# A fused attention and feed-forward block: causal units in another order, one load and one multiply moved

## The chip, the cores and the metric

The kernel runs on one core of a Trainium2 chip. The metric is the device time of one execution in microseconds (us); lower is better. TensorE is called PE in the rows, VectorE DVE, ScalarE ACT, GpSimd POOL and SyncE SP; PEld is TensorE's loading of weights, SPq and the like are the sequencers.

## The reference

For x of shape (2, 2048, 256), a feed-forward half-step, a causal attention with 16 heads of 64 latent columns, and the feed-forward half-step again:

```python
x = x + 0.5 * ffn(layernorm(x));  x = x + attn(layernorm(x));  x = x + 0.5 * ffn(layernorm(x))
# attn
q = (x @ Wq + bq) by head;  k = (x @ Wk + bk) by head;  v = (x @ Wv + bv) by head
att = softmax(where(causal, (q @ Wc) . k * SCALE, -inf))
y = att @ v;  return y @ Wo + bo
```

## The kernel before

The batch has two rows of 2048 tokens, one after the other. For each, the feed-forward part and the projections leave q and k in DRAM (`qk_scratch`) and the values in SBUF (`slots`, one slot for each pair of heads). Then comes the loop over the 8 pairs of heads, written as 4 turns of two pairs (`par` 0 and 1), and after it the output projection and the second feed-forward part. The change lies in the loop over pairs, which runs 16 times in all.

In a pair, `ORDER` (L45) writes out by hand the order of the work. It has a string for each of the four chunks of 512 queries. A letter `f` is a unit of one block of 128 keys that lies wholly before the chunk: 2 heads x 512 queries. A digit is a unit on the diagonal: `0` is 512 queries wide, `1` 384, `2` 256 and `3` 128. `D` is a turn in which TensorE sums the accumulators over partitions (the softmax denominators) for two chunks. There are 40 units (28 of them 512 wide) and 2 D in a pair, so 42 turns. One unit goes through the engines like this:

- TensorE scores it (`score`, L561) into one of three PSUM tiles pa, pb, pd, by its turn (L566). It must wait until ScalarE has taken what the tile held three turns before (`ring_free`).
- ScalarE takes the exponential into one of five buffers `probs` (L837). It waits until the unit five before has been multiplied by the values and added up.
- For a digit, GpSimd zeroes the triangle above the diagonal (L925).
- TensorE multiplies it by the values (`value`, L579), and VectorE adds it to `acc` of the chunk (L1174). The first unit of a chunk is copied (L1167) or added jointly with the second (L1169). Each add waits for the add before.

TensorE works in groups of three turns: first the scores of the next group, then the values of this one (L665 to L683). ScalarE, GpSimd and VectorE go unit by unit in the order of `UNITS`.

The denominators of a pair go a long way. ScalarE copies the sums of a D (L759). SyncE sends them to DRAM (L351) and loads them back, spread out (L354). VectorE inverts them (L1145) after unit 16 of the next pair. SyncE stores them (L356) and loads them spread over the partitions into `rden` (L361). VectorE then multiplies y in `slots` by them in two halves (L1151), at the units in `SCALE_AT` (L71), which are `LAST[2]` = 23 and 26. The first D of a pair (`LATE`, turn 9) is for chunks 2 and 3 of the pair before, the second (`EARLY_SUMS`, turn 29) for chunks 0 and 1 of this one.

SyncE's queue in a pair is: wait until the values of the pair just done are used (L416), load q and k of a later pair (14 DMAs), load its values (L344), then `reciprocals` (L347 to L362).

Of the kernel before, what the change touches and what calls it, by code (L numbers as in the profile page):

```python
# [5 lines left out]
def macaron_block(nc, x, out, ffn_wr, ffn_wk, ffn_wv, mu_r, mu_k, wq, bq, wk_t, bk, wc_t, wv, bv, wo, bo,  # L6
# [22 lines left out]
    PAIRS = HEADS // 2  # L29
# [12 lines left out]
    MASKED = -3.0e38  # L42


    ORDER = ('0123', 'ffff0D123', 'ffffffff0123', 'ffffDffffffff0123')  # L45
    UNITS = []
    for c in range(NCH):
        before = iter(range(BPC * c))
        UNITS += [(c, next(before), 0, False) if i == "f" else (c, BPC * c + int(i), P * int(i), True) for i in ORDER[c].replace("D", "")]
    NU = len(UNITS)  # L50
    FIRST = [u for u in range(NU) if u == 0 or UNITS[u - 1][0] != UNITS[u][0]]
    LAST = [u for u in range(NU) if u == NU - 1 or UNITS[u + 1][0] != UNITS[u][0]]
# [5 lines left out]
    RING = 3  # L58


    TURNS = []
    for c, o in enumerate(ORDER):
        for i in o:
# [2 lines left out]
    NT = len(TURNS)  # L66
    LATE, EARLY_SUMS = [t for t in range(NT) if TURNS[t][0] == "sums"]
    TURN = [t for t in range(NT) if TURNS[t][0] == "unit"]
    EXPED = RING + 1
    GROUPS = NCH // 2  # L70
    SCALE_AT = (LAST[2], LAST[2] + 3)  # L71
    assert NU % NP_BUF == 0 and NT % GROUP == 0 and NT % RING == 0 and LATE >= GROUP

    ctx = ExitStack()
    with ctx:
# [194 lines left out]
        def wait_alone(eng, s, count):  # L270


            eng.wait_ge(s, count)
            eng.sem_inc(waited, 1)
# [17 lines left out]
        def _(sp):  # L292
# [31 lines left out]
            def part_rows(b, p, h, what, part):  # L324
                return qk_scratch[b, what, part, bass.ds(p * (2 * HD) + h * HD, HD), :]

            def load_pair(b, p, par):

                load_qk(b, p, par)
                load_values(p, par)  # L330

            def load_qk(b, p, par):
                q, k = qs[par][:].bitcast(fp32), ks[par][:].bitcast(fp32)
                for h in range(2):
                    for s, qp, kp in PRODUCTS:
                        rows = slice(h * HALF + AT[s], h * HALF + AT[s] + HD)
                        sp.dma_start(q[rows, :], part_rows(b, p, h, 0, qp)).then_inc(pair_loaded[par], 16)
                        sp.dma_start(k[rows, :], part_rows(b, p, h, 1, kp)).then_inc(pair_loaded[par], 16)
                    row = h * HALF + SHIFT_ROW
                    sp.dma_start(q[row:row + 1, :],  # L340
                                 shift_scratch[b, bass.ds(p * 2 + h, 1), :]).then_inc(pair_loaded[par], 16)

            def load_values(p, par):
                sp.dma_start(vb[par][:].rearrange("p a b -> p (a b)"),  # L344
                             slots[:, bass.ds(p, 1), :].rearrange("p o n -> p (o n)")).then_inc(values_loaded[par], 16)

            def reciprocals(n):  # L347

                for g in range(GROUPS):
                    sp.wait_ge(den_copied, n * GROUPS + (2 + g + 1))  # L350
                    sp.dma_start(den_scratch[g], den[0:P:32, g, :]).then_inc(den_sent, 16)  # L351
                sp.wait_ge(den_sent, n * (16 * GROUPS) + (16 * GROUPS + 48))
                spread = "g r (a c) -> (g r a) c"
                sp.dma_start(den_c[:], den_scratch.rearrange(spread, c=2 * T // P)).then_inc(den_back, 16)  # L354
                sp.wait_ge(rden_made, n + 1)
                sp.dma_start(rden_scratch.rearrange(spread, c=2 * T // P), rden_c[:]).then_inc(rden_sent, 16)  # L356
                wait_alone(sp, rden_sent, n * 16 + 16)
                wait_alone(sp, y_scaled, n * 2 + 2)
                for h in range(2):
                    src = rden_scratch.rearrange("g (c h) n -> h (g c) n", h=2)[h:h + 1]  # L360
                    sp.dma_start(rden[h * LAT:(h + 1) * LAT, :, :],  # L361
                                 src.to_broadcast([LAT, NCH, CH])).then_inc(rden_back, 16)  # L362
# [5 lines left out]
            with sp.Fori(0, BATCH) as b:  # L368
# [44 lines left out]
                with sp.Fori(0, PAIRS // 2) as pp:  # L413
                    for par in range(2):
                        n = b * PAIRS + pp * 2 + par
                        wait_alone(sp, valued, n * NU + (NU + NP_BUF))  # L416
                        with sp.If(pp < PAIRS // 2 - 1):
                            later = nc.s_assert_within(pp * 2 + (par + 2), 0, PAIRS - 1,
                                                       skip_runtime_bounds_check_because="the last turn is left out")
                            load_pair(b, later, par)  # L420
                        if par == 0:
                            with sp.Else():
                                sp.dma_start(w_o_low[:].bitcast(fp32), wo_scratch[1]).then_inc(wo_loaded, 16)
                        reciprocals(n)

                sp.dma_start(b_val[:], bv.to_broadcast([P, HEADS * LAT])).then_inc(b_val_loaded, 16)
                for i, low in enumerate((w_q_low, w_kc_low)):
# [3 lines left out]
                for c in range(NCH):  # L431
# [4 lines left out]
                    with sp.If(b < BATCH - 1):  # L436
                        row = nc.s_assert_within(b + 1, 0, BATCH - 1,
                                                 skip_runtime_bounds_check_because="the last row is left out")
# [6 lines left out]
        def _(pe):  # L445
# [103 lines left out]
            def ring_free(n, t):  # L549
                kind, i = TURNS[(t - RING) % NT]  # L550
                back = 1 if t < RING else 0
                if kind == "unit":
                    pe.wait_ge(exped, n * NU + (i - back * NU + EXPED + 1))
                else:
# [15 lines left out]
            def value(n, par, u):  # L570
# [5 lines left out]
                else:  # L576
                    pe.wait_ge(exped, n * NU + (u + EXPED + 1))
                for h in range(2):
# [35 lines left out]
            with pe.Fori(0, BATCH) as b:  # L614
# [72 lines left out]

                wait_alone(pe, exped, (b + 1) * (PAIRS * NU) + EXPED)
                for k, (first, end) in enumerate(O_PASSES):
# [22 lines left out]
        def _(act):  # L712
# [48 lines left out]
            for s in (xnt_copied, gate_ready, k_relu):  # L761
                act.sem_inc(s, 1)
            act.sem_inc(exped, EXPED)
            act.sem_inc(y_copied, 2)
# [92 lines left out]
        def _(pool):  # L857
# [34 lines left out]
            with pool.Fori(0, BATCH) as b:  # L892
# [24 lines left out]
                with pool.Fori(0, PAIRS // 2) as pp:  # L917
                    n0 = b * PAIRS + pp * 2
                    for par in range(2):
                        for u, (c, j, off, diag) in enumerate(UNITS):  # L920
                            if diag:
                                wait_alone(pool, exped, (n0 + par) * NU + (u + EXPED + 1))
                                tile = probs[u % NP_BUF][:, :, off:off + P]
# [18 lines left out]
        def _(dve):  # L942
# [112 lines left out]
            with dve.Fori(0, BATCH) as b:  # L1055
# [87 lines left out]
                def invert(n):  # L1143
                    dve.wait_ge(den_back, n * 16 + 16)
                    v.reciprocal(rden_c[:], den_c[:]).then_inc(rden_made, 1)  # L1145
# [9 lines left out]
                with dve.Fori(0, PAIRS // 2) as pp:  # L1155
                    n0 = b * PAIRS + pp * 2
                    for par in range(2):
                        n = n0 + par
                        for u, (c, j, off, diag) in enumerate(UNITS):
                            if diag:  # L1160
                                dve.wait_ge(masked, n * NDIAG + (DIAG[u] + 1))
                            else:
                                dve.wait_ge(exped, n * NU + (u + EXPED + 1))
                            if u in FIRST:
# [10 lines left out]
                            if u == 16:  # L1175
# [3 lines left out]
                                else:  # L1179
                                    invert(n0)  # L1180
                            if u in SCALE_AT:
                                half = SCALE_AT.index(u)
                                if par == 0:
# [88 lines left out]
```

## Time and profile before

| | us |
|---|---|
| median of 3 runs (lowest, highest) | 1274.04 (1273.04, 1278.92) |
| profiled execution, whole | 1276.99 |
| its span, first to last instruction | 1275.3 |
| PE busy | 1194.6 (94%) |
| DVE busy | 991.1 (78%) |
| ACT busy | 753.7 (59%) |
| POOL busy | 273.4 (21%) |

Matmuls are pipelined and their ends are modelled, so that a busy PE is not PE at its peak. The time that the table's shares average over has stages with different limits: in the loop over pairs all engines work at once, outside it other orders hold. The figures that matter are those of the loop. A pair takes about 48.2 us there.

### The profile page before, as it was taken

The page shows a single profiled execution, that of the slowest core. Times are in us where ns is not written, and L with a number is a line of the kernel's source. Part 1 is how long each engine was busy: PE and PEld are TensorE (multiplying, and loading weights), DVE is VectorE, ACT ScalarE, POOL GpSimd, SP SyncE. Part 2 cuts the span into 40 slices and gives each one's busy share as a digit, 9 for nine tenths or more (in the row PEclk, how much of TensorE's full clock was granted, in tenths as well). Part 3 has the DMA queues.
Part 4 walks back from the last instruction along what each step waited for, and adds up shares of the span by engine and source line. Part 5 has one row for each costly group of instructions (what it writes and reads, how often), then busy time and mean ns, then how long its engine had stood idle before and what let it go on. Part 6 is the DMA issues. An engine that isn't in the chain of part 4 may idle for free.

```text
span 1275.3 us, 21892 instructions
## 1 busy us (share of the span) xinstructions
PE 1194.6 (94%) x6356; PEld 629.0 (49%) x6356; DVE 991.1 (78%) x1265; ACT 753.7 (59%) x924; POOL 273.4 (21%) x363
## 2 busy tenths in 40 slices
PE   6999889999999999989999995999999999998997
PEld 5777523333333333379767772333333333333985
DVE  4876368889888888877878663888888888888774
ACT  3434157777777777751343422777777777776322
POOL 3141222232131131111011321131131222121110
PEclk9999889999999999989999997999999999998999
DMA  6044824264263261121220448063363353411201
GB/s 258 11 166 165 131 75 58 61 117 53 64 117 49 68 109 41 34 69 34 67 69 1 165 130 174 1 112 49 74 106 51 77 94 57 84 35 34 68 34 67
DMA packets 43590, 102.98 MB, mean 81 GB/s; under 512 B 10304, under 2 KB 18624, under 8 KB 36800
## 3 DMA queue, kind: packets, MB, share of 16 engines
q1 hardware_dynamic: 43520, 102.14, 35.3%
q8 instruction: 32, 0.52, 0.2%
q14 instruction: 38, 0.31, 0.1%
HBM read 59.92 MB, written 25.43 MB: 67 GB/s over the span
## 4 chain that ended last, share of the span: by engine, by line
PE 43%; DVE 24%; DMA 15%; issue 10%; ACT 3%; SPq 2%; POOL 1%; DVEq 1%; ACTq 0%; POOLq 0%
DVE acc L1174 17%; PE pc L579 10%; DMA rden<-rden_scratch 7%; PE pd L505 6%; DMA den_scratch<-den 6%; PE pd L493 3%; PE pc L702 3%; PE pc L479 3%; PE pb L470 3%; ACT probs L837 2%; PE pb L702 2%; PE pd L702 2%; PE pb L524 2%; DVE acc L1169 2%; PE pc L524 2%
## 5 line engine op out<-in xcount | busy, mean ns | idle before, releaser
L1174 DVE TENSOR_TENSOR acc<-acc,probs 128x1024 f32<-128x1024 f32 (+2 forms) x528 | 561.0, 1063 | 80.2 <-POOL probs L925 24.3
L579 PE MATMUL pc<-probs,vb 128*64 128x512 f32 (+3 forms) x2560 | 527.9, 547 | 2.2 <-DMA vb<-slots 1.3
L925 POOL TENSOR_SCALAR_AFFINE_SELECT probs<-probs 128x256 f32<-128x256 f32 x256 | 187.5, 743 | 635.6 <-ACT probs L837 635.2
L579 PEld LDWEIGHTS pc<-probs,vb 128*64 128x64 f32 x2560 | 163.3, 138 | 266.6 <-issue 231.5
L837 ACT ACTIVATE probs<-pa 128x1024 f32<-128x1024 f32 (+2 forms) x208 | 179.8, 865 | 165.9 <-PE pa L566 140.1
L837 ACT ACTIVATE probs<-pb 128x1024 f32<-128x1024 f32 (+1 forms) x224 | 213.0, 951 | 44.4 <-DVE acc L1174 33.0
L837 ACT ACTIVATE probs<-pd 128x1024 f32<-128x1024 f32 (+2 forms) x208 | 184.7, 888 | 32.7 <-DVE acc L1174 24.6
L566 PEld LDWEIGHTS pa<-qs,ks 49*128 49x128 f32 x416 | 39.4, 186 | 152.7 <-ACT probs L837 97.5
L566 PE MATMUL pb<-qs,ks 49*128 49x512 f32 (+1 forms) x448 | 91.7, 403 | 21.6 <-ACT probs L837 21.6
L566 PE MATMUL pa<-qs,ks 49*128 49x512 f32 (+2 forms) x416 | 96.3, 459 | 12.7 <-DMA qs<-shift_scratch 9.7
L566 PE MATMUL pd<-qs,ks 49*128 49x512 f32 (+2 forms) x416 | 87.1, 414 | 14.0 <-ACT probs L837 10.8
L721 ACT ACTIVATE xnt<-pa 128x1024 f32<-128x1024 f32 x16 | 16.4, 1024 | 87.0 <-PE pa L453 61.8
L1169 DVE TENSOR_TENSOR acc<-probs,probs 128x1024 f32<-128x1024 f32 x48 | 58.6, 1221 | 11.8 <-ACT probs L837 11.6
L566 PEld LDWEIGHTS pd<-qs,ks 49*128 49x128 f32 x416 | 40.2, 190 | 55.1 <-ACT probs L837 52.8
L972 DVE TENSOR_SCALAR xn<-x_sb,mv,rstd 128x256 f32<-128x256 f32 x96 | 33.2, 410 | 41.9 <-POOL rstd L885 41.9
L566 PEld LDWEIGHTS pb<-qs,ks 49*128 49x128 f32 x448 | 43.5, 191 | 37.9 <-ACT probs L837 37.7
L470 PE MATMUL pb<-rden,w_k 128*128 128x512 f32 x128 | 59.3, 607 | 1.0 <-DVE w_kc_low L1053 0.8
L493 PE MATMUL pd<-w_v,probs 128*128 128x256 f32 x256 | 59.6, 387 | 0.0
L479 PE MATMUL pc<-w_r,x_r 128*128 128x256 f32 x256 | 57.9, 379 | 0.0
L479 PEld LDWEIGHTS pc<-w_r,x_r 128*128 128x128 f32 x256 | 48.6, 190 | 13.4 <-issue 7.7
L1151 DVE TENSOR_TENSOR slots<-slots,rden 128x1024 f32 x28 | 34.2, 1223 | 25.7 <-DMA rden<-rden_scratch 25.7
L493 PEld LDWEIGHTS pd<-w_v,probs 128*128 128x128 f32 x256 | 48.8, 195 | 6.4
(139 smaller groups left out, 1467.4 us busy)
## 6 DMA issues: line engine op xcount, KB each, us to landing
vb<-slots SPq DMA_DIRECT2D x16, 1024.0 KB, 11.3
rden<-rden_scratch SPq DMA_DIRECT2D x32, 512.0 KB, 6.1
qs<-qk_scratch SPq DMA_DIRECT2D x96, 128.0 KB
ks<-qk_scratch SPq DMA_DIRECT2D x96, 128.0 KB
qk_scratch<-q_parts SPq DMA_DIRECT2D x8, 1024.0 KB, 4.2
qk_scratch<-k_parts SPq DMA_DIRECT2D x8, 1024.0 KB, 4.2
x_sb<-in_x SPq DMA_DIRECT2D x8, 512.0 KB, 3.6
out<-x_sb SPq DMA_DIRECT2D x8, 512.0 KB, 3.0
```

What stands on the lines that cost most here:

```text
L470: last = mm(pb[:, mt, :], w_k[:, kt, mt * P:(mt + 1) * P], x_k[c % 2][:, kt, :], start=kt == 0, stop=kt == KT - 1)
L479: last = mm(pc[:, i // 2, (i % 2) * C:(i % 2 + 1) * C], x_r[c % 2][:, kt, i * P:(i + 1) * P], w_r[:, kt, :], start=kt == 0, stop=kt == KT - 1)
L493: last = mm(pd[:, i // 2, (i % 2) * C:(i % 2 + 1) * C], kact[c % 2][:, kt, i * P:(i + 1) * P], w_v[:, kt, :], start=kt == 0, stop=kt == KT ...
L505: last = mm(banks[V_BANK[tile]], xs[c][:, kt, i * P:(i + 1) * P], ws[:, kt, half * CH:(half + 1) * CH], start=k == 0, stop=k == len(steps) ...
L524: last = mm(dst[:, mt, :], ws[:, kt, mt * P:(mt + 1) * P], xs[c][:, kt, :], start=k == 0, stop=k == len(steps) - 1)
L566: last = mm(scores[TURN[u] % RING][:, h, off:], ks[par][rows, j * P:(j + 1) * P], qs[par][rows, c * CH + off:(c + 1) * CH], start=True, st ...
L579: last = mm(pc[h * LAT:(h + 1) * LAT, c % 2, off:], vb[par][:, j, h * LAT:(h + 1) * LAT], probs[u % NP_BUF][:, h, off:], start=u in FIRST, ...
L702: last = mm(o_tile(blk), y, w[:, p, :], start=p == 0 and i == 0, stop=p == PAIRS - 1 and i == 2)
L837: A(probs[u % NP_BUF][:, :, off:], scores[t % RING][:, :, off:], ACT.Exp, scale=SCALE).then_inc(exped, 1)
L925: g.affine_select(out=tile, in_=tile, compare_op=ALU.is_ge, fill=0.0, base=0, pattern=[[0, 2], [1, P]], channel_multiplier=-1).then_inc(ma ...
L1169: v.tensor_tensor(acc[c][:], probs[(u - 1) % NP_BUF][:], probs[u % NP_BUF][:], ALU.add).then_inc(summed, 2)
L1174: v.tensor_tensor(a, a, probs[u % NP_BUF][:, :, off:], ALU.add).then_inc(summed, 1)
```

## The change

- `ORDER` has the narrow units spread among the wide ones of the same chunk, instead of at each chunk's end. The D are at turns 11 and 39 instead of 9 and 29. The number and the widths of the units stay.
- `EXPED`, the number that the semaphore `exped` is set ahead by at the start, is 5 instead of 4, so that its counts differ from those of other semaphores. Everyone who waits for it counts with it.
- `SCALE_AT` is (30, 33) instead of (23, 26).
- SyncE loads the values of the later pair behind `reciprocals` instead of ahead of it.

```diff
-    ORDER = ('0123', 'ffff0D123', 'ffffffff0123', 'ffffDffffffff0123')
+    ORDER = ('0213', 'f01f3ffD2', 'ff2ff01ff3ff', 'ffff3f0fff2ff1Dff')
-    EXPED = RING + 1
+    EXPED = RING + 2
-    SCALE_AT = (LAST[2], LAST[2] + 3)
+    SCALE_AT = (30, 33)
-            def load_pair(b, p, par):
-
-                load_qk(b, p, par)
-                load_values(p, par)
-
                         with sp.If(pp < PAIRS // 2 - 1):
                             later = nc.s_assert_within(pp * 2 + (par + 2), 0, PAIRS - 1,
                                                        skip_runtime_bounds_check_because="the last turn is left out")
-                            load_pair(b, later, par)
+                            load_qk(b, later, par)
                         if par == 0:
                             with sp.Else():
                                 sp.dma_start(w_o_low[:].bitcast(fp32), wo_scratch[1]).then_inc(wo_loaded, 16)
                         reciprocals(n)
+                        with sp.If(pp < PAIRS // 2 - 1):
+                            later = nc.s_assert_within(pp * 2 + (par + 2), 0, PAIRS - 1,
+                                                       skip_runtime_bounds_check_because="the last turn is left out")
+                            load_values(later, par)
```

## Rows read from the trace of the kernel before

**Rows 1.** The page: busy time of PE and DVE; the chain that ended last, by engine.

```profile
PE 1194.6 (94%) x6356; PEld 629.0 (49%) x6356; DVE 991.1 (78%) x1265; ACT 753.7 (59%) x924; POOL 273.4 (21%) x363
PE 43%; DVE 24%; DMA 15%; issue 10%; ACT 3%; SPq 2%; POOL 1%; DVEq 1%; ACTq 0%; POOLq 0%
```

**Rows 2.** Windows, one pair each: start:end, length, busy of PE, PEld, DVE, ACT, POOL.

```profile
354.00:402.40 48.40, 46.30 (x256) 16.68 (x256) 42.00 (x41) 36.77 (x47) 12.25 (x16) 1.00 0.42 77
450.66:498.90 48.24, 46.30 (x256) 16.67 (x256) 41.99 (x41) 36.72 (x46) 12.01 (x16) 1.00 0.44 77
```

**Rows 3.** Timeline of PE in a pair: start, duration, engine, line, out<-in [idle before].

```profile
450.66 0.33 PE L566 MATMUL pa<-qs,ks 49*128 49x128 f32 x2 [0.15 <-ACT probs L837]
451.78 0.51 PE L566 MATMUL pb<-qs,ks 49*128 49x512 f32 x2 [0.80 <-ACT probs L837]
452.75 0.51 PE L566 MATMUL pd<-qs,ks 49*128 49x512 f32 x2 [0.46 <-ACT probs L837]
...
478.93 1.07 PE L587 MATMUL pd<-acc,ones 128*32 128x512 f32 x8
479.93 2.15 PE L579 MATMUL pc<-probs,vb 128*64 128x128 f32 x12
482.01 0.50 PE L566 MATMUL pa<-qs,ks 49*128 49x512 f32 x2
...
482.91 1.94 PE L579 MATMUL pc<-probs,vb 128*64 128x512 f32 x8
...
485.92 2.80 PE L579 MATMUL pc<-probs,vb 128*64 128x512 f32 x12
488.65 0.50 PE L566 MATMUL pa<-qs,ks 49*128 49x512 f32 x2
```

**Rows 4.** Timeline of ACT in the last chunk of the same pair.

```profile
488.43 1.03 ACT L837 ACTIVATE probs<-pd 128x1024 f32<-128x1024 f32 x1 [0.30 <-DVE acc L1174]
```

**Rows 5.** Chain that ended last, 486 to 502: start, duration, what.

```profile
487.09 1.24 DVE acc L1174
...
488.42 1.24 DVE acc L1174
...
493.74 1.36 DVE acc L1174
...
495.19 1.25 DVE acc L1174
```

**Rows 6.** Timeline of DVE in the same pair: the reciprocal and the two multiplies.

```profile
471.36 0.35 DVE L1145 RECIPROCAL rden_c<-den_c 128x32 f32<-128x32 f32 x1 [0.59 <-DMA den_c<-den_scratch]
...
481.02 1.23 DVE L1151 TENSOR_TENSOR slots<-slots,rden 128x1024 f32 x1 [1.87 <-DMA rden<-rden_scratch]
482.16 1.22 DVE L1169 TENSOR_TENSOR acc<-probs,probs 128x1024 f32<-128x1024 f32 x1
...
484.63 1.22 DVE L1151 TENSOR_TENSOR slots<-slots,rden 128x1024 f32 x1
```

**Rows 7.** DVE's idle time ahead of L1151, and of L1145: us, times.

```profile
  DMA rden<-rden_scratch: 25.7, 14
...
  DMA den_c<-den_scratch: 8.4, 10
```

**Rows 8.** Waits of DVE, 450.66 to 498.9: total, times, longest.

```profile
DVE acc L1174 <- POOL probs L925: 1.2, 3, 0.4
DVE rden_c L1145 <- DMA den_c<-den_scratch: 0.6, 1, 0.6
DVE acc L1169 <- ACT probs L837: 0.5, 1, 0.5
```

**Rows 9.** Timeline of SP's queue: first with, then (from 499) without loads ahead.

```profile
457.90 0.57 SPq L344 DMA_DIRECT2D vb<-slots  x1
458.60 2.41 SPq L351 DMA_DIRECT2D den_scratch<-den  x2
469.52 0.36 SPq L354 DMA_DIRECT2D den_c<-den_scratch  x1
...
499.57 9.67 SPq L351 DMA_DIRECT2D den_scratch<-den  x2
510.42 0.32 SPq L354 DMA_DIRECT2D den_c<-den_scratch  x1
```

**Rows 10.** The page's DMA issues: size, median us to landing.

```profile
vb<-slots SPq DMA_DIRECT2D x16, 1024.0 KB, 11.3
```

**Rows 11.** Windows of DVE alone, from L1169 of chunk 2 to the pair's end.

```profile
176.11:208.39 32.28, 29.18 (x26) 1.00 0.01 1
465.56:501.77 36.21, 32.02 (x30) 1.00 0.24 64
```

**Rows 12.** Timeline of POOL: a mask beside VectorE's adds, and one between them.

```profile
497.09 0.94 POOL L925 TENSOR_SCALAR_AFFINE_SELECT probs<-probs 128x256 f32<-128x256 f32 x1 [0.40 <-ACT probs L837]
499.07 0.41 POOL L925 TENSOR_SCALAR_AFFINE_SELECT probs<-probs 128x256 f32<-128x256 f32 x1 [1.04 <-ACT probs L837]
```

**Rows 13.** Timeline of PE at the end of the last pair of a batch row.

```profile
548.96 1.94 PE L587 MATMUL pa<-acc,ones 128*32 128x512 f32 x8 [2.82 <-DVE acc L1174]
```

## The prediction, made before the changed kernel was built or run

> **What bounds the kernel now.** I read the page first. TensorE is busy 94% of the span, but the chain that ended last gives it 43% and VectorE 24% [rows 1], so "busy" alone does not name the limit. The change touches only the loop over pairs, so I read that loop next, in windows of one pair. A pair takes 48.2 to 48.4 us; PE is busy 46.3, DVE 42.0, ACT 36.7 and POOL 12 us of it [rows 2]. Two engines are close to the period, so I worked out what a pair would take if either never waited.
>
> TensorE: three scores of wide units start to end take 482.91 - 482.01 = 0.90 us, the values of three take 488.65 - 485.92 = 2.73 us [rows 3]. That is 1.21 us for a wide unit. A pair has 28 wide units and four each of 384, 256 and 128 columns, in columns as much as 34 wide ones: 41.1 us. The two D take 479.93 - 478.93 = 1.0 us each [rows 3]. With some 1 us for the narrow ones' fixed parts the floor is about 44.1 us.
>
> VectorE: the wide adds of the last chunk start 488.42 - 487.09 = 1.33 us apart [rows 5], since each waits for the one before. Three chunk starts have no add of their own and one is a copy of about 0.7 us, so 30 wide equivalents remain: 39.9 + 0.7. The two multiplies cost 482.16 - 481.02 = 1.14 us each [rows 6], the reciprocal 0.3: together 43.2, and with the fixed part of twelve narrow adds about 43.9 us.
>
> So both floors are 44, and the period is 48.2. The 4 us between are waits, and they change sides within a pair. In the last chunk VectorE is late: ACT waits for the adds, 0.30 us at each wide unit [rows 4]. TensorE pays at the start of the next pair, where it waits 0.15, 0.80 and 0.46 = 1.41 us for exponentials [rows 3]. In the first chunks VectorE has caught up and is idle itself, 1.2 us for masks and 0.5 for an exponential [rows 8]. Between the two it stands for the reciprocals' round trip: 0.59 us before the inversion and 1.87 us before the first multiply [rows 6]. VectorE's queue is in order, so all later adds stand behind that, then ACT for buffers, then TensorE. Over the kernel these are 8.4 us in 10 waits and 25.7 us in 14 [rows 7].
>
> **The change part by part.**
>
> *The multiply at units 30 and 33.* `rden` lands about 9.7 us after the inversion starts (481.02 - 471.36) [rows 6], whatever is loaded. Six or seven more adds at 1.33 us put the multiply 8 to 9 us later than now, so the 1.87 us wait goes whole. What is the stretch worth? The first pair of a batch row has no inversion, no multiply and no wait of that kind: from the joint add of chunk 2 to the end of the pair it takes 32.28 us against 36.21 [rows 11]. The difference is 3.93 us. VectorE is spared there 1.87 + 0.59 + 2 x 1.14 + 0.27 = 5.0 us, so 79% of what VectorE is spared reaches the period. 25.7 x 0.79 = -20.3 us. The bounds are nothing (the multiplies fall where VectorE is latest) and the full 25.7.
>
> *The values' load behind the reciprocals.* It takes a transfer of 1 MB that needs 11.3 us [rows 10] from in front of the small denominators' DMAs. These are done at 469.52, some 9 us after the second is issued. In the last pair of the row, where q, k and values are not loaded, the second is issued at about 509.2 - 0.5 = 508.7 and done at 510.42: 1.7 us [rows 9]. The 14 DMAs of q and k stay in front, so I take 4 us in place of 9. Against that, D moves two turns back, some 2.5 us. The net is 2.5 us earlier, more than the 0.59 us wait: the 8.4 us go, x 0.79 = -6 us (bounds: -8.4, and +30 by the rival below). Who waits behind the moved load? On SP only the next pair's L416, 25 us later. TensorE needs these values in the pair after: issued at about 475 and landed by 486 to 494, used from about 502. That slack of 8 us or more hides it; without that cover each us late would cost a us.
>
> *The order.* Work does not change on any engine. TensorE's wait of 1.41 us comes where values of narrow units (1, 2, 3) last too short to cover three exponentials and where VectorE's lateness comes out. In the new order no group of three turns has less than 1024 columns of values, against 768 now. But VectorE's floor is there too, so I credit only what it is idle at masks and exponentials, 1.7 us [rows 8], and of that less than a third: 0.5 us x 15 = -7.5 us. Bounds: 0 and -21 us (1.41 x 15).
>
> *Masks among wide adds.* A mask takes 0.41 us in a gap and 0.94 us beside an add, and an add beside one takes 1.36 instead of 1.24 us, and the next starts 495.19 - 493.74 = 1.45 instead of 1.33 us later, +0.12 [rows 5, 12]. Some of the 16 masks of a pair now fall where VectorE is idle; spread out, fewer will. I take +0.3 us a pair, +4.5 us (bounds 0 and the slower rival below).
>
> The Trainium skill speaks against this part: SBUF — State Buffer, "Who interferes with whom", says that a VectorE instruction with two SBUF inputs contends with a GpSimd instruction that reads SBUF, and that the second to issue fully blocks. By that rule a mask that starts in the 0.10 us gap would hold the next add for 0.31 us; the row shows 0.12 us for one such add.
>
> *The ends.* The last two units of a row are now wide. TensorE already waits 2.82 us for VectorE there [rows 13], and each wide add is longer than the narrow one it replaces by up to 0.9 us: +1 us x 2 rows = +2. The count `exped` set higher by one costs nothing: it is one increment at the start. The joint add of chunk 1 now needs a mask; it lies where VectorE has time (bounds 0 and 0.5 us a pair, inside the range).
>
> *Sum:* -20.3 - 6 - 7.5 + 4.5 + 2 = -27.3 us, 1.7 us a pair, which leaves a period of 46.5, above both floors. The profiled execution took 1276.99 us (span 1275.3, 1.7 around it) and becomes 1249.7. The median of the runs is 1274.04, 2.95 below it: 1246.7, rounded to 1247.
>
> **The rivals.**
>
> 1. *The balance pays in full.* All waits go (25.7 + 8.4 us) and about half of TensorE's 21: -45 us, 1229. For it: the floors of 44 allow up to -59. Against: two engines at the same floor with few buffers never both keep busy.
>
> 2. *VectorE stays late in the last chunk.* The multiplies (2.3 us) now fall at units 30 and 33, with D only at turn 39; nothing relieves VectorE between. ACT goes on waiting and the wait comes out at TensorE, as now. Half of the gain of the multiply and nothing from the order: -12 us, 1262.
>
> 3. *The round trip gets longer than the way to unit 16.* If q and k alone keep the DMA queue as long as now (9 us), D 2.5 us later makes the inversion wait 3.1 us in place of 0.59. That is +2.5 us x 12 = +30 us, and nothing is left of the gain: about 1272 to 1277. The last pair's 1.7 us speaks against it.
>
> 4. *Slower: the masks block VectorE.* Place: each digit among wide adds. If every mask holds the next add for 0.31 us instead of 0.12, and 16 x 16 masks do so, it costs up to 256 x 0.31 = 79 us; less the 1.1 us or so a pair already paid, +62 us, so about 1247 - 4 + 62 = 1305. It decides against the change from some 0.23 us a mask on (27 us of gain over 256 masks is 0.11 on top of 0.12). The one add in the row speaks against it, and that VectorE when late finds its masks done.
>
> The change does what it says: nothing in it is left to chance but the arrival of data.
>
> **How the numbers follow.** Forecast (gain of 18 to 38 us): 0.62. Rival 1: 0.12. Rival 2 (8 to 18 us): 0.14. Rival 3: 0.06. Rival 4: 0.06. The range takes the forecast, rival 1 and most of rival 2: 1229 to 1264. A measurement of this kernel can tell some 0.5%, 6.4 us, from no change. Faster: 0.62 + 0.12 + 0.14 = 0.88; same 0.06; slower 0.06.
>
> **What would show it.** Right: no idle time ahead of L1151 and about none ahead of L1145; a period of 46 to 47 us; TensorE's idle at the start of a pair below 1 us; DVE's busy time in a pair up by under 1 us. Wrong: L1145 waiting 2 us or more (rival 3); ACT still waiting 0.3 us at each wide unit before units 33 to 39 and TensorE idle behind it (rival 2); the mean of the 128x1024 adds above 1.3 us, or DVE idle for masks more than now (rival 4); any wait of L579 for the values' load.

## The result and the profile after

| | before | after |
|---|---|---|
| median of the runs, us | 1273.54 | 1226.14 |
| ratio to before, 95% interval | | 0.9607 (0.9577 to 0.9637) |
| span of the profiled execution, us | 1275.3 | 1224.3 |
| PE busy, us | 1194.6 | 1164.5 |
| DVE busy, us | 991.1 | 984.9 |

The gain is 47 us; 27 had been forecast, and 1226 lies under the low end of the range, 1229. (The quotient of the two medians is 0.9628, within the interval.) PE is busy 30 us less although its work is the same, so what counts as busy is not work alone. Lines of the changed kernel stand one to five lower than in the kernel before (L1151 is now L1150, L1145 L1144, L925 L924, L566 L565, L579 L578).

The page of the changed kernel, its busy times and its chain by engine, to be held against [rows 1]:

```profile
PE 1164.5 (95%) x6356; PEld 623.8 (51%) x6356; DVE 984.9 (80%) x1265; ACT 745.5 (61%) x924; POOL 321.1 (26%) x363
PE 64%; DVE 15%; issue 12%; POOL 3%; DMA 3%; ACT 2%; DVEq 1%; POOLq 0%; ACTq 0%; SPq 0%
```

DMA fell from 15% of the chain to 3%: the round trip of the reciprocals is off it. Windows of single pairs (columns as in [rows 2]) give the period:

```profile
388.81:434.24 45.43, 45.15 (x260) 16.74 (x260) 41.59 (x42) 36.08 (x46) 16.23 (x18) 1.00 0.46 84
434.24:479.34 45.10, 44.30 (x256) 16.27 (x252) 41.44 (x42) 36.08 (x46) 14.89 (x16) 1.00 0.46 82
```

A pair takes 45.1 us instead of 48.2: 3.1 us in each, and some more in the second pair of each batch row. The rest of the kernel kept its time. POOL alone is busier, 15 to 16 us against 12. VectorE's multiplies and the inversion, from the answers on their lines and the timeline of the same pair:

```profile
L1150 DVE TENSOR_TENSOR slots<-slots,rden x28: 1217/1218/1435, 240.0 to 1116.2; 128x1024 f32 x28
its engine sat idle before it (us, times) until:
who waited for it (us, times):
```
```profile
  DMA den_c<-den_scratch: 4.5, 5
```
```profile
450.46 0.35 DVE L1144 RECIPROCAL rden_c<-den_c 128x32 f32<-128x32 f32 x1
466.19 1.22 DVE L1150 TENSOR_TENSOR slots<-slots,rden 128x1024 f32 x1
471.13 1.22 DVE L1150 TENSOR_TENSOR slots<-slots,rden 128x1024 f32 x1
```

Nothing is listed under "sat idle before it": the 25.7 us of [rows 7] are gone, and of the 8.4 us 4.5 are left. The first multiply comes 15.7 us after the inversion. TensorE at the start of a pair, where it had waited 1.41 us [rows 3]:

```profile
477.74 0.33 PE L565 MATMUL pa<-qs,ks 49*128 49x128 f32 x2
477.90 0.44 PE L565 MATMUL pb<-qs,ks 49*128 49x512 f32 x2
478.19 0.40 PE L565 MATMUL pd<-qs,ks 49*128 49x512 f32 x2
478.51 1.88 PE L578 MATMUL pc<-probs,vb 128*64 128x512 f32 x8
480.55 0.87 PE L578 MATMUL pc<-probs,vb 128*64 128x384 f32 x4 [0.16 <-POOL probs L924]
```

The three scores follow each other at once; 0.16 us remain, and they are for a mask. The chain within this pair shows who sets the time now: TensorE without a break from 436.9 to 463.3, then these pieces, then VectorE until 475.8, and ScalarE and a mask at the end:

```profile
463.38 0.47 ACT probs L836
...
464.02 1.00 POOL probs L924
...
467.33 1.23 DVE acc L1173
...
472.27 0.90 DVE acc L1173
```

So the limit changes hands within a pair: TensorE in the first chunks, VectorE in the last, where the multiplies are.

### The profile page after: what moved, and what is told of

Same layout as the page of the kernel before. It is cut to its first block, busy times and chain, and to the rows that moved or that the text cites. A ratio compares the mean times of both kernels' runs of the same rounds, so it can differ in the third digit from the quotient of the medians.

```text
span 1224.3 us, 21934 instructions
## 1 busy us (share of the span) xinstructions
PE 1164.5 (95%) x6356; PEld 623.8 (51%) x6356; DVE 984.9 (80%) x1265; ACT 745.5 (61%) x924; POOL 321.1 (26%) x363
## 4 chain that ended last, share of the span: by engine, by line
PE 64%; DVE 15%; issue 12%; POOL 3%; DMA 3%; ACT 2%; DVEq 1%; POOLq 0%; ACTq 0%; SPq 0%
PE pc L578 25%; DVE acc L1173 9%; PE pd L504 6%; PE pa L565 4%; PE pd L492 3%; PE pc L478 3%; PE pb L469 3%; PE pc L701 2%; PE pb L565 2%; PE pd L565 2%; ACT probs L836 2%; PE pb L523 2%; POOL probs L924 2%; PE pc L523 2%; PE pb L701 2%
## 5 line engine op out<-in xcount | busy, mean ns | idle before, releaser
L1173 DVE TENSOR_TENSOR acc<-acc,probs 128x1024 f32<-128x1024 f32 (+3 forms) x528 | 554.2, 1050 | 74.9 <-POOL probs L924 25.0
L578 PE MATMUL pc<-probs,vb 128*64 128x512 f32 (+3 forms) x2560 | 526.8, 543 | 4.0 <-DMA vb<-slots 1.5
L924 POOL TENSOR_SCALAR_AFFINE_SELECT probs<-probs 128x256 f32<-128x256 f32 x256 | 235.1, 924 | 532.2 <-ACT probs L836 529.6
L578 PEld LDWEIGHTS pc<-probs,vb 128*64 128x64 f32 x2560 | 161.9, 138 | 275.2 <-issue 217.6
L836 ACT ACTIVATE probs<-pa 128x1024 f32<-128x1024 f32 (+3 forms) x208 | 186.3, 895 | 154.1 <-PE pa L565 142.7
L836 ACT ACTIVATE probs<-pb 128x1024 f32<-128x1024 f32 (+2 forms) x224 | 208.3, 930 | 27.5 <-DVE acc L1173 25.2
L836 ACT ACTIVATE probs<-pd 128x1024 f32<-128x1024 f32 (+3 forms) x208 | 181.1, 871 | 9.6 <-PE pc L578 4.5
L565 PEld LDWEIGHTS pa<-qs,ks 49*128 49x128 f32 x416 | 39.2, 185 | 152.1 <-ACT probs L836 104.2
L565 PE MATMUL pa<-qs,ks 49*128 49x512 f32 (+3 forms) x416 | 97.2, 464 | 11.3 <-DMA qs<-shift_scratch 10.1
L565 PE MATMUL pb<-qs,ks 49*128 49x512 f32 (+2 forms) x448 | 88.2, 387 | 12.1 <-ACT probs L836 11.9
L565 PE MATMUL pd<-qs,ks 49*128 49x512 f32 (+3 forms) x416 | 77.1, 365 | 4.1 <-ACT probs L836 4.1
L720 ACT ACTIVATE xnt<-pa 128x1024 f32<-128x1024 f32 x16 | 16.4, 1026 | 86.2 <-PE pa L452 61.8
L882 POOL TENSOR_SCALAR rstd<-mv 128x4 f32<-128x4 f32 x24 | 5.5, 230 | 207.4 <-DVE mv L962 207.4
L565 PEld LDWEIGHTS pb<-qs,ks 49*128 49x128 f32 x448 | 43.4, 189 | 27.4 <-issue 14.0
L730 ACT ACTIVATE probs<-pb 128x1024 f32<-128x1024 f32 x16 | 16.4, 1024 | 55.7 <-PE pb L469 55.7
```

The lines of the kernel that those rows point to most:

```text
L565: last = mm(scores[TURN[u] % RING][:, h, off:], ks[par][rows, j * P:(j + 1) * P], qs[par][rows, c * CH + off:(c + 1) * CH], start=True, st ...
L578: last = mm(pc[h * LAT:(h + 1) * LAT, c % 2, off:], vb[par][:, j, h * LAT:(h + 1) * LAT], probs[u % NP_BUF][:, h, off:], start=u in FIRST, ...
L836: A(probs[u % NP_BUF][:, :, off:], scores[t % RING][:, :, off:], ACT.Exp, scale=SCALE).then_inc(exped, 1)
L924: g.affine_select(out=tile, in_=tile, compare_op=ALU.is_ge, fill=0.0, base=0, pattern=[[0, 2], [1, P]], channel_multiplier=-1).then_inc(ma ...
L1173: v.tensor_tensor(a, a, probs[u % NP_BUF][:, :, off:], ALU.add).then_inc(summed, 1)
```

## The experiments

Six runs have one or two of the three parts; with the changed kernel they make the full table. Each ratio is to the kernel before, run on the same chip.

| multiply later | new order | values behind | median, us | ratio (95% interval) |
|---|---|---|---|---|
| yes | | | 1258.77 | 0.9872 (0.9846 to 0.9899) |
| | yes | | 1283.17 | 1.0074 (1.0046 to 1.0103) |
| | | yes | 1278.51 | 1.0031 (1.0013 to 1.0049) |
| yes | yes | | 1246.13 | 0.9784 (0.9757 to 0.9811) |
| yes | | yes | 1247.52 | 0.9793 (0.9768 to 0.9819) |
| | yes | yes | 1263.88 | 0.989 (0.9861 to 0.9918) |
| yes | yes | yes | 1226.14 | 0.9607 (0.9577 to 0.9637) |

**Only the multiply later.**

```diff
-    SCALE_AT = (LAST[2], LAST[2] + 3)
+    SCALE_AT = (30, 33)
```

> The kernel before with SCALE_AT (30, 33) and nothing else. Theory A (the wait of VectorE for the reciprocals was the greater part): the 1.9 us wait in 14 pairs goes and most of it reaches the period, -20 us, about 1253. Theory B (the order of the units is the greater part, since TensorE starves at the narrow units whatever VectorE does): VectorE is late in the last chunk anyway, the wait turns into waits of ScalarE and TensorE there, -5 to -12 us, about 1262 to 1268.

Measured: 1258.77, -16 us, between the two. The wait before L1151 is gone, but VectorE's wait before the inversion grew from 8.4 us [rows 7] to

```profile
  DMA den_c<-den_scratch: 13.2, 9
```

In a faster loop VectorE is ready to invert sooner, and the small transfers have not become faster.

**Only the order.**

```diff
-    ORDER = ('0123', 'ffff0D123', 'ffffffff0123', 'ffffDffffffff0123')
+    ORDER = ('0213', 'f01f3ffD2', 'ff2ff01ff3ff', 'ffff3f0fff2ff1Dff')
-    EXPED = RING + 1
+    EXPED = RING + 2
```

> The kernel before with the new ORDER (and the count that goes with it) and nothing else; multiplies stay at units 23 and 26, values load ahead. Theory A: only VectorE's idle time at masks is won, -8 to -15 us, about 1262. Theory B: TensorE no longer starves at the pair's start, -25 us or more, about 1248 or below, though the multiply still waits 1.9 us for its data.

Measured: 1283.17, 9 us slower. Neither theory had that. VectorE's waits say why:

```profile
DVE rden_c L1145 <- DMA den_c<-den_scratch: 44.3, 13, 4.2
...
DVE slots L1151 <- DMA rden<-rden_scratch: 18.7, 13, 1.9
```

63 us of waiting for the reciprocals' way, against 34 before. The 3.4 us in each of 13 waits are near the 3.1 us of the prediction's third rival, but the cause is another. The rival had the sum at turn 11 start the way later. The timelines show the way unchanged and VectorE there sooner. First SyncE's first load of q and VectorE's copy in the kernel before, then the same with the new order:

```profile
450.95 0.35 SPq L337 DMA_DIRECT2D qs<-qk_scratch  x1
...
453.55 0.91 DVE L1167 COPY acc<-probs 128x1024 f32<-128x1024 f32 x1
```
```profile
457.80 0.35 SPq L337 DMA_DIRECT2D qs<-qk_scratch  x1
...
457.83 0.89 DVE L1167 COPY acc<-probs 128x1024 f32<-128x1024 f32 x1
...
476.18 0.36 SPq L354 DMA_DIRECT2D den_c<-den_scratch  x1
...
477.90 0.35 DVE L1145 RECIPROCAL rden_c<-den_c 128x32 f32<-128x32 f32 x1 [3.71 <-DMA den_c<-den_scratch]
```

The small load is issued 18.4 us after the first load of q (476.18 - 457.80), and was so before: 18.6 us (469.52 [rows 9] - 450.95). But VectorE no longer ends a pair late: its copy comes 0.03 us after SyncE's first load instead of 2.6. It is ready to invert after 16.4 us instead of 19.8.

**Order and multiply, without the load's move.** In the changed kernel `load_values` goes back ahead of `reciprocals`, in effect:

```diff
-                            load_qk(b, later, par)
+                            load_pair(b, later, par)
...
-                            load_values(later, par)
```

> The changed kernel with the values' load ahead of the reciprocals as before. If the load's place matters, the inversion waits for the denominators 2 us or more in each pair and the time lies 10 us or more above 1226. If not (both theories allow it), it is within 3 us of 1226.

Measured: 1246.13. By the ratios the load's move is worth 0.9784 - 0.9607 = 1.8%, some 22 us. The wait before the inversion in this run, 1.9 us in each of 13:

```profile
DVE rden_c L1145 <- DMA den_c<-den_scratch: 24.4, 13, 3.9
```

**The old order with the other two parts.** The diff is that of the order run, backwards, on the changed kernel.

> The changed kernel with the old ORDER: multiply later and values' load behind, order as before. Theory A: 20 + 6 of the 47 us are there, about 1247. Theory B: about 1258 or above; TensorE still idle 1 us or more at the start of each pair.

Measured: 1247.52, as theory A had it; the wait before the inversion is 0.2 us in one place. The move of the load is worth 11 us here (1258.77 to 1247.52), though only 13 us of waiting were there to be had. The new order on top is worth 0.9793 - 0.9607 = 1.9%, 24 us, where I had credited 7.5.

**Only the values behind.** The diff is the last part of the change alone.

> The kernel before with the values' load behind the reciprocals and nothing else. The inversion's wait (8.4 us over the kernel) goes, and the wait before the first multiply stays at 1.9 us a pair, since that transfer takes its 9.7 us from the inversion on: -4 to -8 us, about 1268. If the load's place were worth something by itself (less traffic beside the q and k loads), the gain is above 12 us.

Measured: 1278.51, 0.3% slower. From the answers on L1144 and L1150, then a pair's inversion and multiply:

```profile
  DMA den_c<-den_scratch: 0.2, 1
```
```profile
  DMA rden<-rden_scratch: 20.2, 9
  ACT slots L753: 12.6, 5
```
```profile
471.69 0.34 DVE L1144 RECIPROCAL rden_c<-den_c 128x32 f32<-128x32 f32 x1
...
482.11 1.23 DVE L1150 TENSOR_TENSOR slots<-slots,rden 128x1024 f32 x1 [2.29 <-DMA rden<-rden_scratch]
```

The first wait went, as expected, and came back in the second: 32.8 us against 25.7. (The profile puts five of these waits down to ScalarE's copy of y. By the count that the multiply waits for, the copies of the pair before, it had long been done; all 14 are waits for `rden`.) The multiply comes 10.4 us after the inversion instead of 9.7 [rows 6]. The new neighbour of `rden`'s transfer is the 1 MB load, issued right behind it. In the last pair of a batch row no load is issued behind, and there the time is 9.7 us again (9.6 in the second row), against 10.3 to 11.1 us in the 12 others:

```profile
521.28 0.35 DVE L1144 RECIPROCAL rden_c<-den_c 128x32 f32<-128x32 f32 x1
...
531.01 1.23 DVE L1150 TENSOR_TENSOR slots<-slots,rden 128x1024 f32 x1 [1.60 <-DMA rden<-rden_scratch]
```

So the load behind `rden`'s transfer costs it some 0.6 to 1.4 us. That is what the move takes back while the multiply is early.

**The changed kernel with the multiplies back at units 23 and 26.**

```diff
-    SCALE_AT = (30, 33)
+    SCALE_AT = (23, 26)
```

> The changed kernel with the multiplies back at units 23 and 26. Theory C (each part takes away a wait that hides the others' gain: all three are needed): VectorE waits for the transfer of the reciprocals again, 2 us or more a pair, and 15 us or more are lost, 1241 or above. If with the new order VectorE has time to wait, under 8 us are lost, below 1234.

Measured: 1263.88, with single runs from 1258.48 to 1274.03; the profile is that of the 1274.03. Theory C holds: 36 us lost by the ratios, more than twice what the multiply's place was worth alone. VectorE waited 31.9 us before it, and TensorE stood still behind that. The timeline of TensorE in one such place, and windows over it and after it (the seventh figure is the granted clock):

```profile
436.92 0.49 PE L565 MATMUL pa<-qs,ks 49*128 49x512 f32 x2 [1.65 <-ACT probs L836]
437.84 0.50 PE L565 MATMUL pb<-qs,ks 49*128 49x512 f32 x2 [0.42 <-ACT probs L836]
438.75 0.45 PE L565 MATMUL pd<-qs,ks 49*128 49x256 f32 x2 [0.42 <-ACT probs L836]
```
```profile
435.00:441.00 6.00, 3.51 (x18) 1.22 (x16) 5.76 (x6) 4.21 (x5) 0.51 (x1) 0.83 0.00 0
441.00:449.90 8.90, 8.90 (x48) 2.85 (x46) 8.31 (x8) 5.83 (x8) 1.61 (x2) 0.92 0.00 0
450.00:453.40 3.40, 3.40 (x22) 1.18 (x18) 3.16 (x4) 2.33 (x4) 0.84 (x2) 1.00 0.00 0
```

**Values ahead, but the inversion four units later.** It asks what the load's move is worth by itself.

```diff
-                            if u == 16:
+                            if u == 20:
```

> New order and later multiply, values' load ahead of the reciprocals as before (that run had 1246.1), and the inversion after unit 20 instead of 16. If the load's place counts only because the small transfers stand behind it and VectorE waits for them at unit 16, four units more (5 us) cover the wait of 1.3 to 2.0 us and the time falls to 1226 to 1231, as with the load behind. If traffic beside the q and k loads or another wait counts, it stays above 1240.

Measured: 1222.47, ratio 0.9614 (0.959 to 0.9639), the changed kernel's own within the interval. So with the multiplies late the move counts because the small transfers stand behind the load: giving them 5 us more does the same. The table's 22 us are the price of an inversion that comes too early, not of traffic.

**Where the two sums stand.** In the changed kernel, both back at turns 9 and 29, then one at a time:

```diff
-    ORDER = ('0213', 'f01f3ffD2', 'ff2ff01ff3ff', 'ffff3f0fff2ff1Dff')
+    ORDER = ('0213', 'f01f3Dff2', 'ff2ff01ff3ff', 'ffffD3f0fff2ff1ff')   # 9 and 29
+    ORDER = ('0213', 'f01f3Dff2', 'ff2ff01ff3ff', 'ffff3f0fff2ff1Dff')   # 9 and 39
+    ORDER = ('0213', 'f01f3ffD2', 'ff2ff01ff3ff', 'ffffD3f0fff2ff1ff')   # 11 and 29
```

> The changed kernel with the two sums (D) back at turns 9 and 29, narrow units spread as in the change. If the spreading of the narrow units is what feeds TensorE and the place of D matters only for the round trip, the time is 1226 within 4 us, and VectorE's waits for the denominators (4.5 us) are gone. If D at turn 39 is what relieves VectorE at the end of a pair, the time is 5 us or more longer.

> The changed kernel with the first sum (D) at turn 9 instead of 11, the second left at 39. If the second one's place at the end of the pair is what counts (relief for VectorE behind the two multiplies), the time stays within 4 us of 1226. If the first one's place counts, it is at 1234 or above.

> The changed kernel with the second sum (D) at turn 29 instead of 39, the first left at 11. If the second one's place counts, the time is at 1234 or above. If the first one's place counts, it stays within 4 us of 1226.

Measured: 1238.73 (ratio 0.9699), 1225.38 (0.9586) and 1236.0 (0.9675). The sum at turn 39 is the one that counts, 9 to 14 us by the kernels compared; a pair takes 46.0 us with it at 29 and 45.1 with it at 39. The waits for the denominators are not gone with both sums early: 3.4 us in two places, against 4.5 in five. Turn 39 is one of TensorE without an add for VectorE, near the end of the chunk where VectorE is late. With it at 29 and 11, ScalarE waits for adds 10 times in two pairs; with 9 and 39 it does 3 times:

```profile
ACT probs L836 <- DVE acc L1173: 5.6, 10, 1.0
```
```profile
ACT probs L836 <- DVE acc L1173: 2.2, 3, 1.0
```

**The sums late, the narrow units together.** The run with the old order and both other parts, with the sums at turns 11 and 39.

```diff
-    ORDER = ('0123', 'ffff0D123', 'ffffffff0123', 'ffffDffffffff0123')
+    ORDER = ('0123', 'ffff012D3', 'ffffffff0123', 'ffffffffffff01D23')
```

> The run with the old order, the later multiply and the values behind (1247.5), with the two sums moved to turns 11 and 39 and the narrow units left together at the chunks' ends. If the narrow units' place makes the 21 us between that run and the changed kernel, the time stays within 5 us of 1247. If the place of D makes them, it falls to 1235 or below.

Measured: 1246.43, ratio 0.9771 (0.975 to 0.9792) against 0.9793 (0.9768 to 0.9819): no difference. So the order's 24 us are some 12 for spreading the units with the sums left early (0.9793 to 0.9699), and 12 more for the late sum once they are spread.

**Taking work out of the changed kernel.** Three runs leave out part of the computation, each on one engine.

```diff
-  v.tensor_tensor(y, y, rden[...][:, half * (T // 2):(half + 1) * (T // 2)], ALU.mult)
+  v.tensor_tensor(y[:, 0:32], y[:, 0:32], rden[...][:, half * (T // 2):half * (T // 2) + 32], ALU.mult)
```
```diff
-  mm(scores[t % RING][32 * r:32 * (r + 1), 0, :], ones[:], acc[2 * g + r // 2][:, r % 2, :], ...)
+  mm(scores[t % RING][32 * r:32 * (r + 1), 0, 0:64], ones[:], acc[2 * g + r // 2][:, r % 2, 0:64], ...)
```
```diff
-  tile = probs[u % NP_BUF][:, :, off:off + P]     # pattern [[0, 2], [1, P]]
+  tile = probs[u % NP_BUF][:, :, off:off + 8]     # pattern [[0, 2], [1, 8]]
```

> The changed kernel with the two multiplies of each pair in the loop done on 32 columns instead of 1024 (the rest of y is left unscaled). It takes some 2 us of VectorE's work out of each pair. If TensorE is the limit after the change, the time stays within 4 us of 1226. If VectorE still is, it falls by 15 us or more.

> The changed kernel with the denominators' matmuls on 64 columns instead of 512 (the other columns are not summed). Each D takes 1.0 us of TensorE now; some 0.8 us goes, 1.6 us a pair. If TensorE is the limit after the change, the time falls by 20 us or more, to 1206 or below. If VectorE is as close as its 44 us suggest, it falls by 5 to 15 us.

> The changed kernel with each mask on 2 x 8 columns instead of 2 x 128 (most of the triangle is left unmasked), with all its waits. If masks hold VectorE's adds and TensorE's values, the adds beside them get 0.1 us shorter and the time falls by 5 us or more. If TensorE is the limit and masks are done in time, it stays within 4 us of 1226.

Measured: 1206.44 (ratio 0.949, 0.9465 to 0.9514) for the multiply, 1225.84 (0.9645, 0.9621 to 0.9669) for the sums, 1216.1 (0.9573, 0.9546 to 0.96) for the masks. TensorE, which shows almost no idle time, could do 1.6 us less a pair and nothing came of it. VectorE, which shows 3.6 us a pair not busy, gave 15 us by the ratios for 1.9 us less a pair: a pair takes 43.9 to 44.2 us in place of 45.1. Not all of that need be VectorE's own, since in this run the masks' mean fell too, from 924 to 747 ns. With the thin sums TensorE's idle time grows instead. Its waits in two pairs, where the changed kernel has 1.6 us in 2:

```profile
PE pd L565 <- ACT probs L836: 3.3, 4, 0.9
```

The mask's own row on the page, first of the changed kernel, then with thin masks; it was 743 ns in the kernel before.

```profile
L924 POOL TENSOR_SCALAR_AFFINE_SELECT probs<-probs 128x256 f32<-128x256 f32 x256 | 235.1, 924 | 532.2 <-ACT probs L836 529.6
```
```profile
L924 POOL TENSOR_SCALAR_AFFINE_SELECT probs<-probs 128x16 f32<-128x16 f32 x256 | 128.5, 506 | 628.1 <-ACT probs L836 627.4
```

The thin masks' interval touches that of the changed kernel, so their worth is not settled by the medians. Between the copies (L1166) of pairs two apart lie 89.2 us with them (341.64 to 430.85) and 90.5 without, 0.6 us a pair. VectorE's wait before the inversion grew to 10.8 us in this run and to 15.4 with the thin multiply (4.5 in the changed kernel), so masks and multiply may each be worth more than these runs show.

**Less work for VectorE, the computation whole.**

```diff
+                                    o = UNITS[u + 1][2]
-                                    v.tensor_copy(acc[c][:], probs[u % NP_BUF][:]).then_inc(summed, 1)
+                                    v.tensor_copy(acc[c][:, :, 0:o], probs[u % NP_BUF][:, :, 0:o])
+                            elif u - 1 in FIRST and u not in JOINT:
+                                v.tensor_tensor(acc[c][:, :, off:], probs[(u - 1) % NP_BUF][:, :, off:],
+                                                probs[u % NP_BUF][:, :, off:], ALU.add).then_inc(summed, 2)
```

> The changed kernel with less work for VectorE and the whole computation: in chunk 0 only the first 256 columns of unit 0 are copied, and the rest is added jointly with unit 1, in place of a whole copy (0.7 to 0.9 us) and an add that waits for it. This spares VectorE some 0.4 us a pair. If VectorE is the limit after the change, the time falls by 3 to 8 us, to about 1220. If TensorE is, it stays within 1.5 us of 1226.

Measured: 1225.89, ratio 0.9594 (0.9569 to 0.962): no difference, and the same period (900.35 to 945.44). It spares VectorE at the start of a pair, where TensorE leads the chain; the multiply's run spared it in the last chunk, where VectorE does. In this run the chain goes by a mask at the end of the pair:

```profile
944.39 1.40 POOL probs L924
```

## Why the prediction was wrong

**The floors.** TensorE 44.1 us and VectorE 43.9 us a pair were worked out from single rows. TensorE's held: with the multiply left out all but in name a pair takes 43.9 to 44.2 us, and PE is busy in all of it (43.96 of 43.96). No run tests VectorE's by itself; the changed kernel takes 45.1. What failed was to stop at 46.5 between them. Rival 1, "the balance pays in full", was dismissed with the remark that two engines at the same floor with few buffers never both keep busy. No row carried that remark. The rival came within 3 us, in part by luck, since it left the parts' effect on each other out too. The range ended at it although the floors allowed 59 us.

**The multiply, -20.3 us.** The mechanism was right. Alone it gave -16: the 25.7 us of waiting went, but 4.8 us of it came back before the inversion (8.4 to 13.2), which the step left out. Of the net 20.9 us, 79% is 16.5, so the factor may well have held. Beside the new order and the moved load the multiply's place was worth 36.

**The values' load, -6 us.** This is the step that failed most, and with it the sum. I costed it by the 0.6 us a pair that VectorE waits before the inversion in the kernel before. That wait is a difference of two moments: when the small denominators have landed and when VectorE is ready. Counted from SyncE's first load of q in a pair, in the 12 pairs that have loads (the first pair of a batch row with an inversion in brackets where it differs):

| parts | small load issued, us | VectorE ready, us | waits in all, us |
|---|---|---|---|
| none | 18.3 to 18.8 | 19.8 to 21.0 (17.8) | 8.4 |
| multiply | 18.1 to 18.6 | 18.5 to 21.0 (17.8) | 13.2 |
| multiply, order | 18.1 to 18.9 | 18.5 to 18.8 (16.4) | 24.4 |
| order | 18.2 to 18.8 | 16.4 to 17.7 | 44.3 |
| multiply, values | 15.1 to 16.0 | 18.4 (17.7, 17.8) | 0.2 |
| order, values | 15.2 to 16.0 | 16.4 | 12.7 |
| all three | 15.4 to 15.8 | 17.3 to 18.7 (16.4) | 4.5 |

The data lands some 1.7 us after the issue (476.18 to 477.90 above). In these runs the first moment depends on the load's place alone: moving it wins some 2.9 us. The second moves with everything that makes VectorE less late, and there the other two parts win. So each of them ran into this wait, and the load's move was worth -4, 11, 22 and 23 us in the table's four settings (alone, beside the multiply, beside both, beside the order), not 6. The third rival had the size of the wait but not its cause, and I put it beside the forecast as an alternative.

The step's sizes came near by luck. It took D two turns later for 2.5 us of delay; the kernels with the first sum at turn 9 and at turn 11 issue the small load at the same moment (15.2 to 15.8 and 15.4 to 15.8 us), so that costs nothing. It took 4 us from the second small DMA to its end, and in this timeline of SP that is 6.3 us, from its issue at some 442.2 to 448.56 (the load now stands last). The net of 2.5 us compares with the 2.9 measured.

```profile
439.80 2.96 SPq L346 DMA_DIRECT2D den_scratch<-den  x2
...
448.56 0.36 SPq L349 DMA_DIRECT2D den_c<-den_scratch  x1
...
454.03 0.56 SPq L339 DMA_DIRECT2D vb<-slots  x1
```

The cover named for the load held: TensorE waits for values once in the whole kernel, 1.5 us (1.3 before). That the load lengthens `rden`'s transfer was not foreseen.

**The order, -7.5 us.** It is 24 us on top of the other two and 9 us lost by itself. This step failed too: it credited only VectorE's idle time at masks and exponentials and called the rest its floor, where TensorE's wait of 1.41 us at a pair's start went almost whole (0.16 is left). The text took 768 columns for the smallest group of three turns; the old order also has one of 640, beside a sum. That the sum moved to turn 39 relieves VectorE was in the text only as what rival 2 lacked ("D only at turn 39; nothing relieves VectorE between"); it is worth 9 to 14 us.

**The masks, +4.5 us, and the ends, +2 us.** The masks did get longer, 743 to 924 ns, and TensorE's weight loads of L579 wait for them 36.0 us in place of 7.7. Making them thin wins 0.6 us a pair, twice the step's 0.3, but that includes what masks cost before the change. The fourth rival did not come: the mean of the adds fell from 1063 to 1050 ns, and VectorE's idle time for masks before them stayed (24.3 and 25.0 us). The block that the Trainium skill describes (SBUF — State Buffer, "Who interferes with whom") would be on the masks' side, in rows of 0.9 to 1.4 us for an operation that takes 0.41 in a gap between adds [rows 12]. That the shared port is their cause is not shown here; that they get shorter with less beside them is (747 ns with thin multiplies). The ends cost nothing: TensorE waits 2.52 us there, against 2.82 [rows 13].

```profile
524.56 1.07 PE L586 MATMUL pa<-acc,ones 128*32 128x512 f32 x8 [2.52 <-DVE acc L1173]
```

**The sum** was the error above its terms: it added parts that each free the wait on which the others stand. The three parts alone measure -16, +9 and +4 us; together they give -47.

**What stays open.** Which wait sets exactly 45.1 us. Four kernels have this period: the changed one, the one with the inversion later, the one with the joint first add and the one with the first sum at turn 9. TensorE's 44.1 plus about 1 us of waiting for masks would make it, and the thin masks' 0.6 us points there, but no run shows it alone. VectorE's side must come to as much, since the thin sums take 1.6 us from TensorE and leave 45.2.

## What to carry to other kernels

A wait that the profile shows on a fixed-length way (here a round trip by DRAM) is only what sticks out over the work that covers it: before adding up gains, write down when the data lands and when the engine is ready, both from the same start, and cost the wait with the second moment as the other parts will leave it. Work out each engine's floor for a period, and let the range reach down to the higher of them unless a row forbids it. When parts of a change act on the same wait, test them together: here two of three made the kernel slower alone and the three made it 4% faster.

## What the runs showed of the hardware that I had not expected

- An engine that is busy 44.8 of 45.1 us need not be the limit: 1.6 us less of TensorE's work a pair left the time where it was. The ends of its matmuls are modelled, and the chain of waits with a run that takes work out told more than the busy share.
- In the run with the multiplies at units 23 and 26 TensorE waited 1.65, 0.42 and 0.42 us within 3 us. Right behind that, from 438.9 to 442.4, its granted clock was at the lower of its two levels, 1.2 GHz (0.50 over 439.10 to 442.30, 1.00 over 438.00 to 438.90 and from 442.50), and the values from 439.13 took 4.37 us in place of 2.80 [rows 3]. The kernel before had 0.50 over 405.00 to 407.80, behind the waits at a pair's start, and the pair that contains it took 49.3 us from copy to copy instead of 48.2. The same waits at 450.66 [rows 3] left the clock at 1.00 [rows 2]. So a wait can cost TensorE more than its length, and need not. The windows of the changed kernel's pairs show 1.00.

```profile
439.13 4.37 PE L578 MATMUL pc<-probs,vb 128*64 128x512 f32 x12
```
